# Expert biases as split products, tiles evicted by ScalarE, spare products ahead of the tile stage, and a reordered last block of attention

## The diff under test

- The first layer's expert bias is no longer added by ScalarE. Both biases are split into three bf16 pieces, and each hidden half is started by a product of the pieces (3 rows) with a constant; this adds 2 matmuls of 3 x 128 by 128 columns to a tile. ScalarE's relu becomes one operation over 256 columns. The pieces go through DRAM once, early.
- The output tile is evicted by ScalarE instead of VectorE; the six copies of the "dropped" result into the output move from ScalarE to VectorE. `square_final` stays behind all tiles on ScalarE.
- `idle(n)` puts 6 and then 4 products of 448 columns, whose results nobody reads, on TensorE between attention and the first tile's hidden layer.
- Tiles are loaded in groups of 1, 1, 1, 2, 2, 3, 4, ... instead of 5, and TensorE and the load queue read the experts and starts of a group at once.
- In the attention loop VectorE does `post_slots(j - 2)` at pair 5, before the norm work (which moves to 6), instead of pair 7; TensorE's `round_counts(0)` moves from pair 6 to 7, `post_cols` from 9 to 10. Behind attention the places of the last blocks' work between tiles move too.

```diff
-LOADS = 5
+LOADS = [1, 1, 1, 2, 2, 3, 4, 4, 4, 4]
...
-                for t in tiles:
-                    start = sp.value_load(tab_s[0:1, t:t + 1], min_val=0, max_val=SROWS[r] - 128)
+                _, starts = nc.values_load_multi_w_load_instructions(
+                    tab_s[0:1, tiles[0]:tiles[-1] + 1], engines=(mybir.EngineType.SP,), min_val=0, max_val=SROWS[r] - 128)
+                for t, start in zip(tiles, starts):
...
-            def relus(t, e):
+            def relus(t):
 
                 act.wait_ge(s_H, t + 1)
                 if t >= 3:
                     act.wait_ge(s_Y, t - 2)
-                for k in range(FC):
-                    nc.scalar.activation(hm[:, t % 3, k], pS[:, t % 2, k * 128:(k + 1) * 128], ACT.Relu,
-                                         bias=eb1s[:].rearrange("p (e k) -> p e k", k=FC)[:, bass.ds(e, 1), k]
-                                         ).then_inc(s_relu, 1)
+                nc.scalar.activation(hm[:, t % 3].rearrange("p k n -> p (k n)"), pS[:, t % 2, 0:FC * 128],
+                                     ACT.Relu).then_inc(s_relu, 1)
+
+            def take_tile(t):
+
+                act.wait_ge(s_Y, t + 1)
+                nc.scalar.activation(ytile[:, t], pY[t % 3], ACT.Copy, scale=xtile[:, t, D + 1:D + 2]).then_inc(s_yv, 1)
...
+            def idle(n):
+
+                for _ in range(n):
+                    MM(pS[:, 2, 0:BLK], KHL[:, 0:128], QH[:, 0:BLK], start=True, stop=True)
...
                 for k in range(FC):
                     o, q = pS[:, t % 2, k * 128:(k + 1) * 128], slice(k * 128, (k + 1) * 128)
-                    MM(o, ew1h[:, bass.ds(e, 1), q].rearrange("p a f -> p (a f)"), xh[:, t % 3], start=True, stop=False)
+                    MM(o, b1p[:, bass.ds(e, 1), q].rearrange("p a f -> p (a f)"), ones_w[:], start=True, stop=False)
+                    MM(o, ew1h[:, bass.ds(e, 1), q].rearrange("p a f -> p (a f)"), xh[:, t % 3], start=False, stop=False)
...
-                if j == last and p == 6:
+                if j == last and p == 7:
                     round_counts(0)
-                if j and p == 9:
+                if j and p == 10:
                     post_cols(j - 1)
...
-            experts = {}
-            for t in range(2):
-                experts[t] = tile_expert(t)
-                if t == 1:
-                    pe.wait_ge(s_att, NB)
-                turn_tile(t)
+            idle(6)
+            experts = tile_experts(TILE_GROUPS[0])
+            turn_tile(0)
+            pe.wait_ge(s_att, NB)
+            experts.update(tile_experts(TILE_GROUPS[1]))
+            turn_tile(1)
+            idle(4)
...
-                    if j and p == 5:
+                    if j > 1 and p == 5:
+                        post_slots(j - 2)
+                    if j and p == 6:
                         post_center(j - 1)
                         post_variance(j - 1)
-                    if j > 1 and p == 7:
-                        post_slots(j - 2)
...
-            take_tile(21)
             rank_image()
...
             keep_copies()
-            for t in range(24, 33):
-                take_tile(t)
-            final_finite(0)
-            take_tile(33)
...
-            final_norm(0)
-            for c in range(COPIES):
-                choose(0, c)
...
+            keep_dropped(1)
+            for r in range(NR):
+                final_finite(r)
+                final_bounds(r)
+                final_beyond(r)
+                final_add(r)
+                final_select(r)
+                final_center(r)
+                final_norm(r)
+                for c in range(COPIES):
+                    choose(r, c)
```

More of the change, by code:

```diff
@@ L89, in load_groups @@
     for r in range(NR):
-        for t in range(RTILE0[r], RTILE0[r] + RTILES[r], LOADS):
-            groups.append(range(t, min(t + LOADS, RTILE0[r] + RTILES[r])))
+        t, end = RTILE0[r], RTILE0[r] + RTILES[r]
+        for n in LOADS:
+            if t < end:
+                groups.append(range(t, min(t + n, end)))
+                t += n
     return groups
@@ L118, in layout @@
                         ("gp", 1), ("bp", 1), ("wp2", D2), ("bp2", D), ("stack", D), ("base", ROWS), ("image", ROWS),
-                        ("ramp", E), ("gate_b", E), ("gate_w", E), ("eb1", E * FC), ("ids", W), ("offset", NR * E), ("reset", E * GW),
+                        ("ramp", E), ("gate_b", E), ("gate_w", E), ("ids", W), ("offset", NR * E), ("reset", E * GW),
                         ("tiles", max(RTILES)), ("strict", ROWS)):
@@ L177, in pack @@
     put("gate_w", v["L0_ffn_gate_w"])
-    put("eb1", v["L0_ffn_b1"].reshape(E * FC, 128).T)
     r = np.arange(ROWS)[:, None]
@@ L190, in add, with vit_layer @@
     return n + k if k else n
-def vit_layer(nc, packed, x, w1, w2, b2, out, records, results):
+def vit_layer(nc, packed, x, w1, w2, b1, b2, out, records, results, pieces):
     with ExitStack() as ctx:
@@ L233, in vit_layer @@
         ew2 = sb("ew2", [128, E * FC, D])
-        eb1s = sb("eb1s", [128, E * FC])
         wmax = sb("wmax", [128, 8])
@@ L275, in vit_layer @@
         ident16 = sb("ident16", [128, 128], F16)
-        ones_b2 = sb("ones_b2", [PIECES, 128], BF16)
+        ones_w = sb("ones_w", [PIECES, 128], BF16)
         ones_sq = sb("ones_sq", [ROWS, ROWS])
@@ L284, in vit_layer @@
         hm = sb("hm", [128, 3, FC, 128])
-        b2r = sb("b2r", [1, PIECES, E * D])
-        b2_of = sb("b2_of", [1, PIECES, E * D], BF16)
+        bias_r = sb("bias_r", [E, PIECES, F + D])
+        bias_of = sb("bias_of", [E, PIECES, F + D], BF16)
+        b1p = sb("b1p", [PIECES, E, F], BF16)
         b2p = sb("b2p", [PIECES, E, D], BF16)
@@ L413, in vit_layer @@
         s_fill = sem("s_fill")
-        s_b2, ld_b2, ld_b2p = sem("s_b2"), sem("ld_b2"), sem("ld_b2p")
+        s_b2, ld_b2, ld_b2p, st_pieces = sem("s_b2"), sem("ld_b2"), sem("ld_b2p"), sem("st_pieces")
         sc_row = [sem(f"sc_row{r}") for r in range(NR)]
@@ L425, in vit_layer @@
         s_od = sem("s_od")
-        s_oc = sem("s_oc")
         s_out = sem("s_out")
@@ L472, in _ @@
             sp.dma_start(ew2[:], w2.rearrange("e (c p) d -> p (e c) d", p=128)).then_inc(ld_w2, 16)
-            sp.dma_start(b2r[:, 0], b2).then_inc(ld_b2, 16)
+            sp.dma_start(bias_r[:, 0, 0:F], b1).then_inc(ld_b2, 16)
+            sp.dma_start(bias_r[:, 0, F:F + D], b2).then_inc(ld_b2, 16)
             sp.wait_ge(s_f, 1)
@@ L483, in _ @@
             sp.wait_ge(s_b2, 5)
-            for k in range(PIECES):
-                sp.dma_start(b2p[k:k + 1].rearrange("p e d -> p (e d)"), b2_of[:, k]).then_inc(ld_b2p, 16)
+            sp.dma_start(pieces, bias_of[:]).then_inc(st_pieces, 16)
+            sp.wait_ge(st_pieces, 16)
+            sp.dma_start(b1p[:], pieces[:, :, 0:F].rearrange("e k f -> k e f")).then_inc(ld_b2p, 16)
+            sp.dma_start(b2p[:], pieces[:, :, F:F + D].rearrange("e k d -> k e d")).then_inc(ld_b2p, 16)
             for g, tiles in enumerate(TILE_GROUPS):
@@ L565, in split_bias @@
             def split_bias():
-                pool.wait_ge(ld_b2, 16)
+                pool.wait_ge(ld_b2, 32)
                 for k in range(PIECES):
@@ L570, in split_bias @@
                         pool.wait_ge(s_b2, 2 * k - 1)
-                        nc.gpsimd.tensor_tensor(b2r[:, k], b2r[:, k - 1], b2_of[:, k - 1], ALU.subtract).then_inc(s_b2, 1)
+                        nc.gpsimd.tensor_tensor(bias_r[:, k], bias_r[:, k - 1], bias_of[:, k - 1], ALU.subtract).then_inc(s_b2, 1)
                         pool.wait_ge(s_b2, 2 * k)
-                    nc.gpsimd.tensor_copy(b2_of[:, k], b2r[:, k]).then_inc(s_b2, 1)
+                    nc.gpsimd.tensor_copy(bias_of[:, k], bias_r[:, k]).then_inc(s_b2, 1)
             def length_root(j):
@@ L630, in _ @@
             scatter_rows(last - 1)
-            for t in range(4, 14):
+            for t in range(4, 10):
                 scatter_results(t)
             scatter_rows(last)
-            for t in range(14, NTILE):
+            for t in range(10, NTILE):
                 scatter_results(t)
@@ L774, in gate_exp @@
                 nc.scalar.activation(lg[:, 3], lg[:, 2], ACT.Exp).then_inc(s_pe, 1)
[L776 to L784, removed]
             def take_columns(t):
@@ L806, in _ @@
             take_values(last)
-            act.wait_ge(s_wscale, 1)
             take_columns(0)
-            e = tile_expert(0)
             take_columns(1)
             for t in range(NTILE):
-                relus(t, e)
+                relus(t)
+                if t:
+                    take_tile(t - 1)
                 if t + 2 < NTILE:
                     take_columns(t + 2)
-                if t + 1 < NTILE:
-                    e = tile_expert(t + 1)
-                if t == 1:
+                if t == 0:
                     gate_exp(last - 1)
@@ L820, in _ @@
                     dropped_rows(last - 1)
-                if t == 7:
+                if t == 8:
                     h2_rows(last)
-                if t == 9:
```

(92 more changed lines are left out.)

## What the kernel has to compute

```python
q = k = tokens                                   # [B, 784, 64]
tokens = jnp.concatenate([q, k, tokens], axis=1) # each token three times
h = silu(layernorm(tokens @ Wp1 + bp1)) @ Wp2 + bp2
# attention: all tokens of all images against each other
f = l2norm(h.reshape(B * N, C))
attn = softmax(f @ f.T)
h = _layernorm(h + l2norm(0.8 * f + 0.2 * attn @ f))
# experts: top one of 8, capacity C, 64 -> 256 -> 64
logits = x @ gate_w + gate_b
idx = argmax(softmax(logits))
pos = position of the token in its expert's queue
kept = pos < C
hmid = relu(einsum("ecd,edf->ecf", buf, w1) + b1[:, None, :])
ybuf = einsum("ecf,efd->ecd", hmid, w2) + b2[:, None, :]
y = nan_to_num(ybuf[idx, pos] * (prb * kept)[:, None])
out = _layernorm(h + y)
```

## Baseline

| | before |
|---|---|
| median of 3 runs | 382.89 us (380.45 to 383.08) |
| profiled execution | 383.21 us, span 381.4 us |
| TensorE busy | 297.7 us (78%) |
| VectorE busy | 272.1 us (71%) |
| ScalarE busy | 172.9 us (45%) |
| GpSimd busy | 131.1 us (34%) |
| mean granted TensorE clock | 0.773 |
| attention's last value products | end at 256.96 us |
| first tile turned | 259.76 us |
| last output products of the tile stage | 351.18 to 352.29 us |
| one tile: `pS<-xh,ew1h` and `pS<-xh,ew1l` matmuls | 4, 299 and 293 ns each in the mean, issued about 0.11 us apart |
| one tile: `ex<-pR,xtile` eviction on VectorE | 283 ns |
| one tile: relu with bias on ScalarE | 2 of 362 ns |
| one tile: scatter on GpSimd | 0.97 us, about 1.28 us from one to the next when back to back |

### Profiler output for the unedited kernel

How to read it: one execution, slowest core, us unless ns; L and a number is a source line. 1 busy time by engine, 2 the same in 40 slices (tenths; PEclk the granted TensorE clock), 3 DMA queues, 4 the chain that set the end, 5 groups by cost and what they waited for, 6 DMA issues and landing times.

```text
span 381.4 us, 6699 instructions
## 1 busy us (share of the span) xinstructions
PE 297.7 (78%) x1987; PEld 197.4 (52%) x1987; DVE 272.1 (71%) x740; ACT 172.9 (45%) x356; POOL 131.1 (34%) x139
## 2 busy tenths in 40 slices
PE   3799545389999999999999999487884969999000
PEld 3569415286654644545555555136664847777000
DVE  2792486789999999998998989672840533229895
ACT  1452024246658656466564665152532526653100
POOL 2420000037236114437144361440265555557100
PEclk9997556579999999999999999795555555555555
DMA  7690000029900000000000000001210012200136
GB/s 184 165 165 2 0 1 2 1 74 417 386 6 3 2 0 7 8 3 12 2 6 8 1 14 2 6 18 31 40 37 13 12 26 46 71 25 8 29 90 162
DMA packets 14396, 19.89 MB, mean 52 GB/s; under 512 B 9996, under 2 KB 11609, under 8 KB 13466
## 3 DMA queue, kind: packets, MB, share of 16 engines
q1 hardware_dynamic: 11318, 14.88, 13.6%
q10 hardware_dynamic: 900, 2.95, 3.0%
q0 software_dynamic: 2144, 1.64, 1.5%
HBM read 7.02 MB, written 12.79 MB: 52 GB/s over the span
## 4 chain that ended last, share of the span: by engine, by line
DVE 33%; PE 31%; issue 8%; ACT 5%; another core or an unknown queue 2%; SPq 1%; ACTq 1%; DMA 0%; DVEq 0%; POOL 0%
DVE esum L1530 12%; PE pR L1001 5%; PE pR L1094 5%; PE pS L1094 2%; PE pS L982 2%; PE pS L984 2%; PE pS L1081 2%; PE pS L1080 2%; DVE big L1645 2%; ACT ex L736 1%; PE pR L1038 1%; PE pR L1019 1%; PE pR L1022 1%; ACT hm L799 1%
## 5 line engine op out<-in xcount | busy, mean ns | idle before, releaser
L1530 DVE TENSOR_TENSOR esum<-esum,ex 128x896 f32<-128x896 f32 x77 | 85.0, 1104 | 7.9 <-ACT ex L736 3.4
L1001 PE MATMUL pR<-ex,V 128*64 128x448 f32 x336 | 83.3, 556 | 0.0
L736 ACT ACTIVATE ex<-pS 128x896 f32<-128x896 f32 (+1 forms) x61 | 53.5, 885 | 38.4 <-PE pS L984 37.2
L616 POOL DMA_INDIRECT results<-ex,xtile x39 | 40.1, 1029 | 53.9 <-DVE ex L1566 45.0
L982 PE MATMUL pS<-QH,KHL 128*64 128x448 f16 x229 | 45.7, 359 | 0.0
L984 PE MATMUL pS<-QL,KHL 128*64 128x448 f16 x229 | 45.4, 356 | 0.0
L563 POOL TENSOR_TENSOR ps_small<-ps_small,half_neg 112x4 f32<-112x4 f32 x12 | 19.9, 1658 | 62.1 <-DVE ps_small L1407 38.7
L608 POOL DMA_INDIRECT records<-record,slot x28 | 33.6, 1202 | 19.1 <-issue 9.6
L736 ACT ACTIVATE ex<-pR 128x896 f32<-128x896 f32 (+1 forms) x30 | 26.7, 891 | 16.1 <-PE pR L984 15.1
L799 ACT ACTIVATE hm<-pS,eb1s 128x128 f32<-128x128 f32 x78 | 24.3, 362 | 14.8 <-PE pS L1081 9.3
L1001 PEld LDWEIGHTS pR<-ex,V 128*64 128x64 f32 x336 | 25.5, 138 | 8.6 <-issue 1.8
(11 more groups left out here) (275 smaller groups left out, 573.7 us busy)
## 6 DMA issues: line engine op xcount, KB each, us to landing
records<-xtile SPq DMA_DIRECT2D x7, 1155.0 KB, 13.0
ew<-in_L_ffn_w SPq DMA_DIRECT2D x3, 512.0 KB, 8.3
xtile<-records SPq DMA_DIRECT2D x39, 33.0 KB, 1.8
img<-in_x SPq DMA_DIRECT2D x6, 196.0 KB
img<-in_x ACTq DMA_DIRECT2D x6, 196.0 KB
out_h<-big SPq DMA_DIRECT2D x6, 140.0 KB
out_h<-big ACTq DMA_DIRECT2D x6, 140.0 KB
results<-ex,xtile POOLq DMA_INDIRECT x39
```

The source lines that it names most:

```text
L616: nc.gpsimd.indirect_dma_start(results[r], bass.IndirectOffsetOnAxis(xtile[:, t, D:D + 1].bitcast(U32), 0), ytile[:, t], None, bounds_chec ...
L736: nc.scalar.activation(o, i, ACT.Exp, scale=1.0 / (SPLIT * SPLIT)).then_inc(s_exp, 1)
L1001: i = MM(pR[t * D:(t + 1) * D, 0, 0:BLK], tile_values(2 * p + t), ex[:, g % NE, t], start=(p == 0), stop=(p == LAST - t))
L1530: i = V_.tensor_tensor(total, total, ex[:, g % NE], ALU.add)
```

## Measured

Change in run time: +3.7%.

The changed kernel took 399.39 us (median of 10 runs, 393.24 to 400.03), the kernel before 383.33 us beside it. The ratio is 1.037 (95% interval 1.032 to 1.043): slower, where faster by 5% was forecast.

What follows compares the result with a forecast made beforehand. Three stretches decide: last attention block, tile stage (TensorE, or GpSimd's scatter or ScalarE at full clock) and tail. 382.9 - 4.5 - 1 - 12 - 2 = 363.4 us; predicted 364 us, range 346 to 378.

Steps and rivals of the forecast that it cites:

- the prediction's own terms: With half clock: last attention block -4.5 us, first tile's smaller load group -1, tile stage +3, tail -2, from 382.9 us.
- the part ahead of it: Before the tile stage: TensorE's wait for slots removed, about -4.5 us, and first tile loaded in a group of one, -1 us.
- the price of the bias products: Tile stage at half clock: two bias products add about 0.22 us a tile, some 6 us over the bound tiles.
- the gain of 12 us from full clock in part of the stage: Tile stage: spare products carry full clock into part of it, -12 us; up to -30 us if full speed holds.
- TensorE's wait on the slots: Last attention block: TensorE's count waits 4.90 us for VectorE's slots; slots at pair 5, count at 7, about -4.5 us.
- The end: Tail: VectorE's end of round 0 waits for ScalarE's square, started 2.4 us after TensorE's last product; shorter delay, -2 us.
- The way to a slower kernel that the prediction named: Clock falls at first tile; bias products and ScalarE's longer chain cost about 12 us against 6 gained: 389 us; slower 0.04.

## Review

### Why the prediction was wrong

**In one sum.** With the clock at half in the tile stage the prediction's own terms give 382.9 - 4.5 - 1 + 3 - 2 = 378.4 us, still a gain; 399.39 us were measured. Of the 21 us between them the tile stage is 18 (it grew by 20.9 us and not by 3), and the part ahead of it 3 (it gave 2.2 us and not 5.5). So the clock, which the prediction left open, is not what turned the gain into a loss: the price of the bias products is.

**The tile stage: the price of two products.** The prediction priced the two bias products at 0.11 us each, the spacing that TensorE's 128-row products have at half clock, 0.22 us a tile. They cost 0.65 us a tile (2.39 us a step with them, 1.74 us without). The main cause of the slowdown is these products: with them left out the kernel took 381.23 us, 1% under the 383.87 us of the kernel before, and with them 399.39 us. About half of these 18 us, and two thirds of the 0.65 us, come from their few rows: giving the products 128 rows, 125 of them zero, brought the step to 1.95 us and the kernel to 389.69 us, while reading the same bits as fp16 changed nothing (398.87 us, step 2.39 us). Behind a 128-row product a 3-row one starts 0.24 to 0.25 us later and not 0.11, and the next 128-row product 0.21 us behind it. The sum agrees: four passages between 3 and 128 rows in a tile at 0.10 to 0.14 us over the usual spacing are 0.48 us, two more products at 0.11 us are 0.22, and two pairs of weight products stand 0.02 us closer, together 0.66 against 0.65 measured. That such a passage costs more was there to be read before, in the second layer's bias product of 3 rows (timeline of the kernel before, TensorE alone):

```profile
337.04 0.28 PE L1081 MATMUL pS<-xh,ew1l 128*128 128x128 f16 x1
337.27 0.23 PE L1091 MATMUL pR<-b2p,ones_b 3*128 x1
337.43 1.11 PE L1094 MATMUL pR<-ew,hm 128*128 x4
```

It stands 0.23 us behind its neighbour, and its follower 0.16 us behind it.

The Trainium skill, "TensorE: Matmul & The Clock Gate", section "Step-by-step: what each phase is for", says that TensorE pulls weight loads ahead of running matmuls if the row groups do not conflict or if the load goes to the background weight buffer, and that the row count does not matter to the time of a load. The loads themselves took 0.10 us at 3 rows and 0.11 to 0.12 us at 128 rows beside them (0.15 us where all products had 128), which about agrees; that the load of a 3-row product did not start ahead of its product behind a 128-row one, nor the other way round, is what these traces add. The same page, section "The mechanism", says in a list of what overlaps that loads overlap running matmuls only when the row group differs. These traces do not agree: the loads of 128-row products ran under the 128-row product before (starts 0.11 us apart), and those beside a 3-row product did not.

**The clock.** The second failed step was the gain of 12 us from full clock in part of the stage, argued from short bursts of work in the embedding stage that kept the clock up. Full clock lasted until 264 us, some 4 us into the stage, and then went to half with TensorE busy for the whole stretch; up to 370 us it stayed there. Without the spare products it fell about 5 us earlier, and the kernel took 400.01 us, a difference that the spread of the runs hides. A term of 12 us rested on an analogy with a short stretch of another stage, and that stage said the opposite a little later (window of the kernel before: stretch, length; busy of PE, PEld, DVE, ACT, POOL; clock; DMA):

```profile
34.00:38.00 4.00, 4.00 (x23) 4.00 (x22) 0.00 (x0) 0.55 (x2) 0.00 (x0) 0.51 0.00 0
```

There too the clock fell with TensorE busy for the whole stretch. The rows of the tile stage itself, 24 of 25 us busy at half clock and no way back up, also spoke against it.

**The last block of attention: the wait moved.** The prediction took 4.5 us for TensorE's wait on the slots. The slots came in time, but a later piece of TensorE's program, the transposes of the block before, needs the tile table that VectorE makes from the same count, and it waited 4.33 us for that; the clock fell there as before (0.77 in 248 to 252 us). The blocks of attention from the second to the sixth also became longer, by 0.5 to 0.6 us each (24.6 us and not 24.0 in most), while the first became 0.8 us shorter. With that went longer waits: VectorE waits up to 1.4 us a block for the gate's products (4.3 us in four waits, 2.0 before), and TensorE as long for ScalarE's rows. That the later places of this work made the blocks longer is argued from these waits; no run puts one of them back. The first tile was turned 0.5 us earlier, not 5.5.

**The end: right.** From the last tile's output products to the end it took 28.3 us, where it had been 30.4; 2 us were forecast, for the reason that held: the square now starts 0.25 us behind TensorE's last product and not 2.4. Moving the evictions away from VectorE lets it come early to the end of the large round, but its next step needs a square that stands behind all tiles on ScalarE, and VectorE waited 14.6 us for it.

**The way to a slower kernel that the prediction named** was half right: the clock stood at half and the bias products cost in full, but ScalarE's longer chain did not set the pace (with the bias products out and every eviction still on ScalarE the step was 1.74 us). Its time, 389 us, was made with the same wrong price.

**A term put at nothing: the order on GpSimd.** Without the bias products the first output product comes at 261.87 us, 3.6 us earlier than before, and the end is 2.2 us shorter, but the tile stage is 90.5 us long and was 85.5, so the traced executions differ by 0.8 us and the medians by 2.6. GpSimd now does the last block's row scatters ahead of results 10 and on, where it did them ahead of 14 and on; it waits for the slots (12 to 15 us) and then has a backlog: 12 scatters back to back in the changed kernel, 13 without the bias products, 7 in the kernel before. While they last, ScalarE and VectorE go on late after TensorE's products, by 4.4 and 8.9 us in the changed kernel. Two steps took 7.38 and 6.10 us there, 4.36 and 11.42 us without the bias products, and at the like place 4.68 and 3.56 us in the kernel before. With the row scatters put six results later in the changed kernel, the row was 7 long, the two steps took 4.17 and 3.50 us and the kernel 393.09 us, 6 us less. The prediction had no term for this. The backlog is also a part of why taking off 0.65 us a tile returned 15.9 us in the stage and not 25: beyond the steady step these two steps cost 12.3 us without the bias products and 8.7 us with them. Where the other 5 us went is not shown.

### What to carry to other kernels

Where TensorE sets the pace, do not price an added product by its columns or by the usual spacing alone: read the starts around a product of the same row count, if the kernel has one. Here a product of few rows between products of 128 rows broke the overlap of weight loads twice, and padding it with zero rows was cheaper. When a wait is taken out by moving one piece of an engine's program, look for the next piece that needs something made from the same result. And before an in-order queue is made to wait for something late, count what will pile up behind it.

### What the runs showed of the hardware

- A passage between a product of 3 rows and one of 128 cost 0.10 to 0.14 us over the usual 0.11 at half clock, whichever way round, and the step of 2.39 us was the same with bf16 and with fp16. At full clock a hidden half with its 3-row product took 0.38 us (first products at 260.18 and 260.56 us), against 0.54 us at half clock.
- TensorE's clock went from full to half in a stretch in which it was busy 2.00 of 2.00 us before and after (262 to 264 and 264 to 266 us) and did not come back up to 370 us, though the engine was busy 93.7 of these 106 us and 20.00 of 20.00 from 340 to 360 us. In attention it came back a few microseconds after a wait (1.2 GHz in 252 to 256 us, 2.4 GHz again from 257 us).
- While GpSimd issued 12 indirect DMAs back to back (309 to 324 us), ScalarE went on 4.4 us and VectorE 8.9 us after the product that each waited for had ended; with 7 in a row it was 1.2 and 2.2 us. One of the late waits ended while the 12 still ran (321.3 us), the others 2 us behind the last of them.
